# Decode that ends with a small weight slice, padded down rows, shifted differences on GpSimd, and new instruction orders

## The chip, the cores and the metric

The kernel runs on one core of a Trainium2 chip. The metric is the device time of one execution in microseconds (us); lower is better. Times of the kernel before are given as the median of three runs, with lowest and highest. One execution was also profiled; every duration below is from that execution.

A core has a TensorE (PE in the profile, with the row PEld for its weight loads), a VectorE (DVE), a ScalarE (ACT), a GpSimd (POOL) and a queue engine SyncE (SP). Each works through its own list of instructions in the order of the program. Semaphores hold an instruction back until another engine has got far enough, and everything behind it on that engine waits too.

## The reference, cut to what matters

One macaron block on x of 2048 tokens by 256 channels, all in float32:

```
x = x + 0.5 * ffn(layernorm(x))          # "A" below
x = x + attn(layernorm(x))               # RWKV time mix, then channel mix ("M")
x = x + 0.5 * ffn(layernorm(x))          # "C" below

ffn(h):  w = lut[idx] for gate, up (688 x 256) and down (256 x 688), idx in 0..15
         down( silu(gate(h)) * up(h) )

attn(x): xn = layernorm1(x);  xx = xn shifted by one token
         k, v, r = (xn*m + xx*(1-m)) @ W for three m and W
         wkv: a scan over the tokens with running maximum, numerator, denominator
         x = x + (sigmoid(r) * wkv) @ Wo
         xn2 = layernorm2(x), shifted and mixed in the same way
         h = relu(ck @ Wck)^2  (1024 wide);  return x + sigmoid(cr @ Wcr) * (h @ Wcv)
```

The mix xn*m + xx*(1-m) is computed as xx + m*(xn - xx); the difference xn - xx is one subtraction over a chunk.

## The kernel before, in words

The tokens are cut in 8 chunks of 256 (`CT`). Channels or hidden units lie on the 128 partitions, and a chunk is a tile of 128 x 512 numbers for most elementwise work.

**Precision.** A matmul on plain float32 operands is run by TensorE in more passes than one on rounded operands (fp32r). For most weights the kernel therefore splits weight and activation into a rounded part (`_hi`) and the rest (`_lo`), and adds three cheap products: hi*hi, lo*hi and hi*lo. ScalarE rounds (`split_hi`, L734), GpSimd or VectorE subtracts (L1768, L1154). The first feed forward of the first four chunks, its down product and all 256 x 256 products of attention skip one or both of these splits.

**Decode.** The three index arrays arrive by DMA in nine slices (`ORDER`): six for gate and up (`gu`, the last with only 48 of 128 hidden units, 192 columns instead of 512) and three for down (`dn`). A slice of indices becomes weights by a tree: ScalarE makes eight leaves, each one of two lookup values by bit 0 of the index (`leaves_of`, L744), VectorE extracts the other bits (`take_mask`, L1166) and picks between leaves in three levels (`choose`, L1175), ScalarE writes the rounded weight (`weight_hi`) and VectorE the rest (`weight_lo`). The slice `dn 2` holds hidden units 512 to 687: 128 whole rows and 48 rows in a second tile.

**Early stage.** While the decode runs, chunks 0 to 3 go through the first feed forward in pairs ("quarters" of 512 tokens): `early_normalise` (ScalarE), `early_transposes` (TensorE), `early_z_hi` and `early_z_lo`, then for every slice `early_gate_up(k, q)` (12 products of 512 columns, 6 for the small slice), `early_silu`, `early_product`, and `early_down(k, c)` into one accumulator per chunk. The down product of `k = 5` uses 48 partitions, the others 128. In total 12 gate/up units and 24 down products.

**After it.** Chunks 4 to 7 go through the first feed forward (A tiles), and each chunk in turn through time mix, wkv scan, output product (`att_out`), channel mix (`ck`, `cv`, `cr`) and the last feed forward (C tiles). Rounds 3 to 6 are a loop body `steady(it)`, the same on each engine; the rounds before and after are written out, call by call, per engine. This order by hand is the only planner: nothing is reordered later. The stretch between the early stage and the steady rounds is called the fill here.

**Around the change.** `time_dx` and `channel_dx` (L1348, L1370) are the shifted differences, on VectorE. `down(s, c, it)` takes tiles p = 0, 1, 2: for each it waits for the rounded hidden tile (`a_hh`), and for the rest (`lo_of`), then a last product with `w_tail` adds the 48 rows. `last(d)` adds the result to x and SP writes the chunk out. `keep_warm` stands in the code and is not called.

## Time and profile before

| | us |
|---|---|
| median of 3 runs (lowest, highest) | 413.2 (413.1, 413.87) |
| the profiled execution | 412.37 |
| its span, first to last instruction | 410.6 |
| PE busy | 376.8 (92%) |
| DVE busy | 328.1 (80%) |
| ACT busy | 285.9 (70%) |
| POOL busy | 206.4 (50%) |

The profiled execution is 0.83 below the median, and 1.77 of it lies outside the span. PE is busy when any product is under way, so its idle time is where it waited for operands. "Idle before, releaser" in a row of the trace is how long the engine stood still before an instruction and whose signal ended that. A time that starts a row is counted from the start of the span.

### The profile page before, as it was taken

What the parts mean: (1) busy time and instruction counts of PE and PEld (TensorE: products, weight loads), DVE (VectorE), ACT (ScalarE), POOL (GpSimd) and SP (SyncE); (2) the same over time, 40 slices, a digit from 0 to 9 for tenths busy, and PEclk for the clock granted to TensorE, in tenths of its full rate; (3) what the DMA queues carried; (4) which work ended last, traced back from release to release, by engine and by line L of the source; (5) the groups of instructions that cost most, each with busy time, mean ns of one, the idle gap of its engine ahead of it and who ended that gap; (6) DMA issues with size and microseconds to landing.
All of it is one profiled execution on the core that took longest, in us unless ns stands there. A gap on an engine that the chain in (4) does not pass through costs nothing. (4 is left out here: it accounts for less than half of the span.)

```text
span 410.6 us, 7550 instructions
## 1 busy us (share of the span) xinstructions
PE 376.8 (92%) x2644; PEld 349.8 (85%) x2644; DVE 328.1 (80%) x586; ACT 285.9 (70%) x514; POOL 206.4 (50%) x284
## 2 busy tenths in 40 slices
PE   0287899998989999999999999999999999999996
PEld 0165788688988989999999999999999999999995
DVE  3999999635789989988989998998998999673422
ACT  5999997945686874874777686586497496536322
POOL 5400000596844563394567649539547555835333
PEclk9999999999999999999999999999999999999999
DMA  7910001120000000000000000000000000000000
GB/s 204 290 47 1 2 0 66 64 77 3 2 0 2 0 2 1 2 2 0 2 26 2 2 26 2 2 26 2 0 15 15 0 2 26 2 2 26 2 27 26
DMA packets 10245, 10.21 MB, mean 25 GB/s; under 512 B 1456, under 2 KB 8800, under 8 KB 10208
## 3 DMA queue, kind: packets, MB, share of 16 engines
q1 hardware_dynamic: 10208, 9.74, 7.5%
...
## 5 line engine op out<-in xcount | busy, mean ns | idle before, releaser
L1768 POOL TENSOR_TENSOR hid_lo<-hval,hid_hi 128x512 fp32r<-128x512 f32 x56 | 75.1, 1347 | 45.6 <-ACT hid_hi L734 45.5
L397 PE MATMUL gu<-z_hi,w_gu_hi 128*128 128x256 f32 (+1 forms) x264 | 68.0, 289 | 2.4 <-issue 1.2
L397 PE MATMUL gu<-z_hi,w_gu_lo 128*128 128x256 f32 (+1 forms) x264 | 65.1, 278 | 0.0
L734 ACT CAST hid_hi<-hval 128x512 fp32r<-128x512 f32 x68 | 41.8, 618 | 30.1 <-DVE hval L1250 21.2
L397 PEld LDWEIGHTS gu<-z_hi,w_gu_hi 128*128 128x128 f32 (+1 forms) x264 | 49.3, 187 | 3.4 <-issue 1.6
L744 ACT ACTIVATE leaf<-bits,lutb,lutd 128x512 f32<-128x512 int32 (+1 forms) x69 | 48.7, 776 | 3.4 <-DVE bits L1161 3.3
L397 PEld LDWEIGHTS gu<-z_hi,w_gu_lo 128*128 128x128 f32 (+1 forms) x264 | 49.3, 187 | 0.3
L397 PE MATMUL gu<-z_lo,w_gu_hi 128*128 128x256 f32 (+1 forms) x264 | 44.2, 278 | 0.1
L397 PEld LDWEIGHTS gu<-z_lo,w_gu_hi 128*128 128x128 f32 (+1 forms) x264 | 36.3, 187 | 0.3 <-DVE z_lo L1154 0.3
L397 PE MATMUL gu<-cmk_hi,w_ck_hi 128*128 128x256 f32 x128 | 35.1, 307 | 0.0
L1260 DVE TENSOR_TENSOR hval<-sil,gu 128x512 f32<-128x512 f32 x32 | 21.6, 678 | 13.9 <-POOL hid_lo L1768 9.9
L397 PE MATMUL gu<-w_down_hi,hid_hi 128*128 128x256 f32 x120 | 31.3, 291 | 1.2 <-DVE hval L1253 1.2
L1775 POOL TENSOR_TENSOR w_down_lo<-w_dr,w_down_hi 128x512 fp32r<-128x512 f32 x2 | 2.5, 1266 | 59.1 <-ACT w_down_hi L734 59.1
L397 PE MATMUL gu<-cmk_hi,w_ck_lo 128*128 128x256 f32 x128 | 31.5, 279 | 0.0
L397 PE MATMUL bankC<-w_cv_hi,hid_hi 128*128 128x256 f32 x128 | 31.4, 280 | 0.0
L397 PE MATMUL bankC<-w_cv_lo,hid_hi 128*128 128x256 f32 x128 | 31.0, 278 | 0.0
L397 PE MATMUL gu<-w_down_lo,hid_hi 128*128 128x256 f32 x120 | 30.2, 282 | 0.0
L888 ACT ACTIVATE sil<-gu 128x512 f32<-128x512 f32 x32 | 18.9, 592 | 14.9 <-PE gu L397 14.7
L880 ACT ACTIVATE sil<-gu 128x512 f32<-128x512 f32 x24 | 14.3, 596 | 18.9 <-PE gu L397 18.7
L1317 DVE RECIPROCAL kv_m<-n 128x256 f32<-128x256 f32 x16 | 27.1, 1727 | 0.1
L1250 DVE TENSOR_TENSOR hval<-sil,gu 128x512 f32<-128x512 f32 x24 | 16.3, 679 | 13.6 <-ACT sil L880 11.4
L1731 POOL TENSOR_TENSOR veps<-mv,eps 128x2 f32<-128x2 f32 x20 | 5.6, 278 | 39.8 <-DVE mv L1236 39.7
...
## 6 DMA issues: line engine op xcount, KB each, us to landing
...
```

Source lines behind the costliest of these rows:

```text
L397: mm = pe.matmul(o, l, m, start=first, stop=last, skip_group_check=True)
L734: return act.copy(dst, src)
L744: ins = act.activation(leaves[n % 2][:, j, 0:cols(n)], bit0[n % 2][:, 0:cols(n)], ACT.Identity, bias=lutb[:, 2 * j:2 * j + 1], scale=lutd[ ...
L880: act.activation(sil[:, SLOTS[i]], flat(gate), ACT.Silu).then_inc(a_sil[s], 1)
L888: act.activation(sil[:, SLOTS[TILES.index(("M", g))]], flat(ck_bank(g)), ACT.Relu).then_inc(a_rl, 1)
L1250: dve.tensor_tensor(h, g, flat(up), ALU.mult).then_inc(v_h[s], 1)
L1260: dve.tensor_tensor(hval[:, q], sil[:, q], flat(ck_bank(g)), ALU.mult).then_inc(v_h2, 1)
L1317: dve.reciprocal(kv_m[:, f], n2[:, f]).then_inc(v_rc, 1)
L1731: pool.tensor_tensor(veps[:, k], mv[:, k, :, 1], eps[:, 0:TT], ALU.add).then_inc(g_ve[k], 1)
L1768: pool.tensor_tensor(hid[1][:, hid_pair(tile)], whole, hid[0][:, hid_pair(tile)].bitcast(F32), ALU.subtract).then_inc(lo_of(stage, p, 1)[0 ...
L1775: pool.tensor_tensor(w_down[1][:, at], w_dr[:, at], w_down[0][:, at].bitcast(F32), ALU.subtract).then_inc(g_dlo, 1)
```

## The change

Seven edits.

1. In `ORDER` the slice `gu 5` (192 columns) is decoded last and `dn 2` before it.
2. The 48-row tile of `dn 2` is written with all 128 rows, the others multiplied by zero (`rows`, a 0/1 column made by GpSimd at the start); all early down products then use 128 partitions.
3. `time_dx` and `channel_dx` move from VectorE to GpSimd, and the mixes wait for semaphores.
4. In the last `down` (chunk 7) tile p = 2 is one float32 product of the unsplit hidden tile with unsplit weights, instead of three products on split parts; ScalarE and GpSimd split only its 48-row part.
5. `keep_warm(8)` and `keep_warm(5)` are called at the end of TensorE's list: 13 products of 256 columns into a bank that is not read again.
6. The loads of the channel-mix weights share three semaphores instead of six.
7. The written-out orders of TensorE, ScalarE, VectorE and GpSimd and the bodies of `steady` are new.

```
@@ -278,7 +280,7 @@
                 need(eng, *done(stage, p, c + 1))
 
 
-        ORDER = [("gu", 0), ("gu", 1), ("dn", 0), ("gu", 2), ("gu", 3), ("dn", 1), ("gu", 4), ("gu", 5), ("dn", 2)]
+        ORDER = [("gu", 0), ("gu", 1), ("dn", 0), ("gu", 2), ("gu", 3), ("dn", 1), ("gu", 4), ("dn", 2), ("gu", 5)]
         NSL = len(ORDER)
...
@@ -370,12 +372,12 @@
             sp.wait_ge(a_whi, NSL - 1)
             sp.wait_ge(v_wlo, lows(NSL - 2))
             for k in range(KC):
-                sp.dma_start(raw_ck[:, k], wck[:, k]).then_inc(l_late[k], 16)
-            sp.dma_start(raw_cv[0], wcv[:, 0:2]).then_inc(l_late[KC], 16)
+                sp.dma_start(raw_ck[:, k], wck[:, k]).then_inc(l_late[0], 16)
+            sp.dma_start(raw_cv[0], wcv[:, 0:2]).then_inc(l_late[1], 16)
 
             sp.wait_ge(p1_dn, EARLY * KI)
             for k in range(1, KH // 2):
-                sp.dma_start(raw_cv[k], wcv[:, 2 * k:2 * k + 2]).then_inc(l_late[KC + k], 16)
+                sp.dma_start(raw_cv[k], wcv[:, 2 * k:2 * k + 2]).then_inc(l_late[2], 16)
             for d in range(NC):
                 sp.wait_ge(v_out, d + 1)
...
@@ -416,10 +418,11 @@
                          [h[0:rows, ka, t * P:(t + 1) * P] for h in acts], "acts")
                         for kw, ka in tiles for t in range(TT)]
 
-            def keep_warm(count, bank):
-
+            def keep_warm(count):
+
+                pe.wait_ge(v_x2, NC)
                 for _ in range(count):
-                    pe.matmul(bank[:, 0, :], w_gu[0][:, 0:P], w_gu[0][:, P:P + CT], start=True, stop=True, skip_group_check=True)
+                    pe.matmul(bankA[:, 0, :], w_gu[0][:, 0:P], w_gu[0][:, P:P + CT], start=True, stop=True, skip_group_check=True)
 
 
...
@@ -455,11 +458,10 @@
                 n = slice_of("dn", k // 2)
                 pe.wait_ge(a_whi, n + 1)
                 u = unit(slice_of("gu", k), c * CT // QT)
-                rows = P if k < FULL else ILAST
                 pe.wait_ge(v1_h, u + 1)
                 need(pe, v1_zl, c + 1 if k == 0 else 0)
                 whole((k == 0, k == KI - 1),
-                      [(acc[c][:, t, :], hid1[0:rows, k % 2, c * CT + t * P:c * CT + (t + 1) * P], w_dr[0:rows, k, :])
+                      [(acc[c][:, t, :], hid1[:, k % 2, c * CT + t * P:c * CT + (t + 1) * P], w_dr[:, k, :])
                        for t in range(TT)]).then_inc(p1_dn, 1)
 
             pe.wait_ge(g_ident, 2)
...
@@ -529,6 +531,14 @@
                 need(pe, g_dlo, IP * (c == 0))
                 need(pe, a_dhi, (IP + 1) * (c == 0))
                 for p in range(IP):
+                    if (s, c, p) == (1, NC - 1, IP - 1):
+
+                        pe.wait_ge(v_h[1], upto(IP, p, c + 1))
+                        q = SLOTS[TILES.index(("C", p))]
+                        whole((False, False), [(down_bank[1][:, t, :], hval[:, q, t * P:(t + 1) * P], w_dr[:, FULL - 1, :])
+                                               for t in range(TT)])
+                        pe.wait_ge(*lo_of("C", p, c + 1))
+                        continue
                     pe.wait_ge(a_hh[s], upto(IP, p, c + 1))
                     at = [(k, hid_at("AC"[s], k)) for k in (2 * p, 2 * p + 1) if k < FULL]
                     product((p == 0, False), [lo_of("AC"[s], p, c + 1)], tok(down_bank[s], w_down, hid, at))
...
@@ -727,6 +737,8 @@
             gate_up(("C", 1), 7, 9)
             gate_up(("C", 2), 7, 9)
             down(1, 7, 10)
+            keep_warm(8)
+            keep_warm(5)
 
         @block.scalar
         def _(act):
...
@@ -749,6 +761,12 @@
             def weight_hi(n):
 
                 act.wait_ge(v_sel, 3 * (n + 1))
+                if ORDER[n] == ("dn", IP - 1):
+
+                    act.wait_ge(g_rows, 2)
+                    split_hi(w_dr[:, FULL - 1], leaves[n % 2][:, 0, 0:C])
+                    act.activation(w_dr[:, FULL], leaves[n % 2][:, 0, C:], ACT.Identity, scale=rows[:, 0:1]).then_inc(a_whi, 1)
+                    return
                 for to, tree in split_of(n, 0):
                     ins = split_hi(to, tree)
                 ins.then_inc(a_whi, 1)
...
@@ -800,7 +818,7 @@
             def split_late_raws(n0, n1):
                 for n in range(n0, n1):
                     raw, hi, _ = raws[n]
-                    act.wait_ge(l_late[n], 16)
+                    act.wait_ge(*((l_late[0], 16 * KC) if n < KC else (l_late[1], 16) if n == KC else (l_late[2], 16 * (KH // 2 - 1))))
                     split_hi(hi, raw).then_inc(a_raw, 1)
 
             def normalise(k, c, dst, src, free):
...
@@ -896,7 +914,10 @@
                 values = hval[:, SLOTS[TILES.index(tile)]].rearrange("p (a b) -> p a b", a=2)
                 if stage != "M" and p == IP - 1:
                     need(act, g_zero, 1)
-                    split_hi(hid[0][:, hid_pair(tile)], values)
+                    if (stage, c) == ("C", NC - 1):
+                        split_hi(hid[0][0:ILAST, hid_pair(tile).start + 1], values[0:ILAST, 1])
+                    else:
+                        split_hi(hid[0][:, hid_pair(tile)], values)
                     split_hi(hid_tail[stage][HIROW:HIROW + ILAST], values[0:ILAST, 1]).then_inc(done, 1)
                 else:
                     split_hi(hid[0][:, hid_pair(tile)], values).then_inc(done, 1)
...
             early_gate_up(1, 0)
+            early_gate_up(1, 1)
...
-            early_normalise(0)
...
+            early_normalise(0)
+            leaves_of(1, (1, 0))
+            weight_hi(0)
...
 
             def early_residual(c):
-                dve.wait_ge(p1_dn, EARLY * (KI - 2) + 2 * c + 2)
+                dve.wait_ge(p1_dn, EARLY * (KI - 1) + c + 1)
                 dve.scalar_tensor_tensor(xs[:, c], acc[c][:], 0.5, xs[:, c], ALU.mult, ALU.add).then_inc(v1_x1, 1)
...
+                dve.wait_ge(g_dx2, c + 1)
                 mix_whole(cmix[:, j], xn2, dxc, ("cmr", "cmk")[j]).then_inc(v_cm, 1)
...
+                dve.wait_ge(g_dx1, b + 1)
                 mix_whole(mix[:, j], xn1, dx, ("tmk", "tmv", "tmr")[j]).then_inc(v_xm, 1)
-
-            def time_dx(b):
-                dve.wait_ge(a_xn1, b + 1)
-                need(dve, v_xm, 3 * b)
-                dve.tensor_tensor(dx[:], xn1[:, :, 1:CT + 1], xn1[:, :, 0:CT], ALU.subtract).then_inc(v_dx1, 1)
-                dve.wait_ge(v_dx1, b + 1)
...
-            def channel_dx(c):
-                dve.wait_ge(a_xn2, c + 1)
-                need(dve, v_cm, 2 * c)
-                dve.tensor_tensor(dxc[:], xn2[:, :, 1:CT + 1], xn2[:, :, 0:CT], ALU.subtract).then_inc(v_dx2, 1)
-                dve.wait_ge(v_dx2, c + 1)
-
...
+            pool.memset(rows[:], 1.0).then_inc(g_rows, 1)
+            pool.wait_ge(g_rows, 1)
+            pool.affine_select(out=rows[:], in_=rows[:], compare_op=ALU.is_ge, fill=0.0, base=ILAST - 1,
+                               pattern=[[0, 1]], channel_multiplier=-1).then_inc(g_rows, 1)
...
-                    pool.tensor_tensor(hid[1][:, at], whole[:, 0], hid[0][:, at].bitcast(F32), ALU.subtract)
+                    if (stage, c) != ("C", NC - 1):
+                        pool.tensor_tensor(hid[1][:, at], whole[:, 0], hid[0][:, at].bitcast(F32), ALU.subtract)
                     pool.tensor_tensor(tail[0:ILAST], whole[0:ILAST, 1], hid[0][0:ILAST, at + 1].bitcast(F32),
                                        ALU.subtract).then_inc(lo_of(stage, p, 1)[0], 1)
...
+            def time_dx(b):
+                pool.wait_ge(a_xn1, b + 1)
+                need(pool, v_xm, 3 * b)
+                if b == 0:
+                    pool.wait_ge(p1_gu, NQ * KI)
+                pool.tensor_tensor(dx[:], xn1[:, :, 1:CT + 1], xn1[:, :, 0:CT], ALU.subtract).then_inc(g_dx1, 1)
+
+            def channel_dx(c):
+                pool.wait_ge(a_xn2, c + 1)
+                need(pool, v_cm, 2 * c)
+                pool.tensor_tensor(dxc[:], xn2[:, :, 1:CT + 1], xn2[:, :, 0:CT], ALU.subtract).then_inc(g_dx2, 1)
+
...
 
             def steady(it):
                 a, b, c, f, d = it + AHEAD, it, it - 1, it - 2, it - 3
-                both(c)
                 rsqrt(3, f)
+                channel_dx(c)
                 denominator(b)
-                normed(b)
                 hidden_lo(("M", 0), c)
                 hidden_lo(("M", 1), c)
+                both(c)
+                hidden_lo(("M", 2), c)
+                normed(b)
                 rsqrt_double(b + 1)
-                hidden_lo(("M", 2), c)
                 hidden_lo(("M", 3), c)
                 hidden_lo(("C", 0), f)
+                time_dx(b + 1)
                 rsqrt(2, b)
                 hidden_lo(("C", 1), f)
                 hidden_lo(("C", 2), f)
@@ -1819,53 +1839,59 @@
             first_leaves()
             early_rsqrt(0)
             early_rsqrt(1)
...
```

Of the written-out orders the rows of three places stand below, before and after.

ScalarE at the start of decode. `leaf` are the eight leaves of a slice (11 rows in one are slices 0 and 1), `z_tok` and `hval` with `xs` the normalised first and second pair of chunks, `z0q_hi` their rounded transposes by accumulator, `w_gu_hi` the rounded weight of a slice. Before:

```order
L744 ACTIVATE leaf<-bits,lutb,lutd 128x512 x2
L763 ACTIVATE z_tok<-xs,nbias,rstd 128x256 x2
L763 ACTIVATE hval<-xs,nbias,rstd 128x256 x2
L744 ACTIVATE leaf<-bits,lutb,lutd 128x512 x4
L734 CAST z0q_hi<-bankT 128x2x256
L734 CAST z0q_hi<-bankA 128x2x256
L744 ACTIVATE leaf<-bits,lutb,lutd 128x512 x2
L763 ACTIVATE z_tok<-xs,nbias,rstd 128x256 x2
L763 ACTIVATE hval<-xs,nbias,rstd 128x256 x2
L744 ACTIVATE leaf<-bits,lutb,lutd 128x512 x2
L734 CAST w_gu_hi<-leaf 128x512
```

The same place of the changed kernel:

```order
L756 ACTIVATE leaf<-bits,lutb,lutd 128x512 x11
L781 ACTIVATE z_tok<-xs,nbias,rstd 128x256 x2
L781 ACTIVATE hval<-xs,nbias,rstd 128x256 x2
L756 ACTIVATE leaf<-bits,lutb,lutd 128x512 x2
L746 CAST w_gu_hi<-leaf 128x512
L810 ACTIVATE wdec<-par 128x2
L746 CAST z0q_hi<-bankT 128x2x256
L756 ACTIVATE leaf<-bits,lutb,lutd 128x512 x8
L746 CAST z0q_hi<-bankA 128x2x256
L781 ACTIVATE z_tok<-xs,nbias,rstd 128x256 x2
L781 ACTIVATE hval<-xs,nbias,rstd 128x256 x2
```

The first rounded weight moved ahead, and all eight leaves of the third slice now stand before the second normalisation.

ScalarE in the fill, around the first chunk's wkv exponentials. `sil` are the SiLUs of the A tiles of chunk 5, `ex` the exponentials and what prepares them, ACT_TABLE_LOAD a switch between the sets of functions. Before:

```order
L880 ACTIVATE sil<-gu 128x512
L734 CAST hid_hi<-hval 128x512
L882 ACTIVATE sil<-gu 128x256
L883 ACTIVATE sil<-gu 48x256
L840 ACTIVATE ex<-ng 128x512
L841 ACTIVATE ex<-ng 128x512
L843 ACT_TABLE_LOAD
L843 ACTIVATE ex<-ex 128x1024
```

The same place of the changed kernel:

```order
L858 ACTIVATE ex<-ng 128x512
L859 ACTIVATE ex<-ng 128x512
L861 ACT_TABLE_LOAD
L861 ACTIVATE ex<-ex 128x1024
L746 CAST hid_hi<-hval 128x512
L865 ACTIVATE ex<-ng,upw 128x256
L866 ACTIVATE ex<-ng,nupw 128x256
L869 ACTIVATE ex<-ex 128x1024
L898 ACT_TABLE_LOAD
L898 ACTIVATE sil<-gu 128x512
L900 ACTIVATE sil<-gu 128x256
L901 ACTIVATE sil<-gu 48x256
```

The second and third SiLU of chunk 5 moved behind both groups of exponentials and two table loads.

TensorE at the end of its list: the last tiles of `down` for chunk 7. Before:

```order
L397 MATMUL gu<-w_down_lo,hid_hi 128x256
L397 MATMUL gu<-w_down_hi,hid_lo 128x256 x4
L397 MATMUL gu<-w_down_hi,hid_hi 128x256
L397 MATMUL gu<-w_down_hi,hid_lo 128x256 x2
L403 MATMUL gu<-w_tail,hid_lo 128x256 x4
```

The same place of the changed kernel:

```order
L399 MATMUL gu<-w_down_lo,hid_hi 128x256
L399 MATMUL gu<-w_down_hi,hid_lo 128x256 x4
L405 MATMUL gu<-w_dr,hval 128x256 x2
L405 MATMUL gu<-w_tail,hid_lo 128x256 x4
L425 MATMUL bankA<-w_gu_hi 128x256 x13
```

The six products of tile p = 2 are now two, on `hval` and `w_dr`, and the 13 filler products stand last.

## Rows read from the trace of the kernel before

**Rows 1.** Early, fill, rounds, tail: length, busy PE, PEld, DVE, ACT, POOL; then PEclk.

```profile
13.16:84.29 71.13, 60.22 (x244) 46.28 (x244) 63.05 (x96) 65.45 (x105) 11.90 (x12) 1.00 0.17 56
84.29:198.37 114.08, 109.43 (x815) 103.41 (x815) 92.75 (x174) 76.61 (x143) 68.00 (x99) 1.00 0.03 8
198.37:389.22 190.85, 190.26 (x1450) 183.77 (x1449) 160.74 (x285) 128.50 (x240) 112.28 (x146) 1.00 0.03 10
389.22:410.60 21.38, 16.91 (x140) 16.26 (x138) 5.14 (x9) 6.47 (x14) 7.34 (x8) 0.96 0.08 25
```

**Rows 2.** What PE waited for: us in total, times, longest.

```profile
PE gu L450 <- DVE hid L1206: 2.2, 2, 1.8
...
PE gu L397 <- issue: 1.2, 2, 0.8
PE gu L397 <- DVE hval L1253: 1.2, 1, 1.2
...
PE bankA L403 <- DVE ng L1321: 0.2, 1, 0.2
```

**Rows 3.** The order of time of PE, early: start, us, line, operation.

```profile
20.23 1.12 PE L432 MATMUL bankB<-ident,z_tok 128*128 128x128 f32 x4 [5.13 <-ACT hval L763]
...
22.15 2.07 PE L450 MATMUL gu<-z0q_hi,w_gu_hi 128*128 128x512 f32 x4
...
27.43 1.18 PE L450 MATMUL gu<-z0q_hi,w_gu_hi 128*128 128x512 f32 x4 [0.22 <-ACT z0q_hi L734]
...
46.88 1.28 PE L450 MATMUL gu<-z0q_hi,w_gu_hi 128*128 128x512 f32 x4
...
57.12 1.09 PE L450 MATMUL gu<-z0q_hi,w_gu_hi 128*128 128x512 f32 x4
...
59.90 1.02 PE L403 MATMUL bankT<-w_dr,hid 128*128 128x256 f32 x4
60.76 1.03 PE L403 MATMUL bankA<-w_dr,hid 128*128 128x256 f32 x4
...
75.82 2.19 PE L403 MATMUL bankT<-w_dr,hid 128*128 128x256 f32 x8 [0.51 <-ACT w_dr L734]
77.94 2.19 PE L403 MATMUL bankA<-w_dr,hid 128*128 128x256 f32 x8
```

**Rows 4.** The order of time of ACT, early.

```profile
9.54 1.52 ACT L744 ACTIVATE leaf<-bits,lutb,lutd 128x512 f32<-128x512 int32 x2 [0.47 <-DVE bits L1161]
10.96 1.07 ACT L763 ACTIVATE z_tok<-xs,nbias,rstd 128x256 f32<-128x256 f32 x2
...
12.93 2.91 ACT L744 ACTIVATE leaf<-bits,lutb,lutd 128x512 f32<-128x512 int32 x4
15.75 0.56 ACT L734 CAST z0q_hi<-bankT 128x512 fp32r<-128x512 f32 x1
```

**Rows 5.** The order of time of DVE, one choice of the first level.

```profile
19.16 2.45 DVE L1175 COPY_PREDICATED leaf<-bits,leaf 128x2048 f32<-128x2048 int32 x1
```

**Rows 6.** Two stretches of ACT: first exponentials with their table load, second exponentials.

```profile
110.47:113.88 3.41, 3.38 (x5) 1.00 0.02 5
115.41:118.12 2.71, 2.68 (x6) 1.00 0.00 0
```

**Rows 7.** The order of time in the tail, POOL, PE and DVE.

```profile
404.85 0.74 POOL L1764 TENSOR_TENSOR hid_lo<-hval,hid_hi 128x256 fp32r<-128x256 f32 x1 [1.39 <-ACT hid_lo L734]
...
406.32 0.50 PE L397 MATMUL gu<-w_down_hi,hid_lo 128*128 128x256 f32 x2 [0.76 <-POOL hid_lo L1765]
...
407.34 0.69 DVE L1375 SCALAR_TENSOR_TENSOR xs<-gu,xs 128x512 f32<-128x512 f32 x1 [3.63 <-PE gu L403]
```

**Rows 8.** The order of time of POOL and DVE, one multiply and two equal sums.

```profile
119.89 1.62 POOL L1801 TENSOR_TENSOR kv_m<-kv_m,ex 128x512 f32<-128x512 f32 x1
...
120.39 1.67 DVE L1307 TENSOR_TENSOR ng<-ng,n 128x512 f32<-128x512 f32 x1
...
283.39 0.71 DVE L1307 TENSOR_TENSOR ng<-ng,n 128x512 f32<-128x512 f32 x1
```

626 lines of the change are left out of this document (326 added, 300 removed).

## The prediction

> **What bounds the kernel now.** I read the page first: PE is busy for 376.8 of the 410.6 us span, so a gain must either close one of PE's gaps or take work off it. The table of stages says where the gaps are [rows 1]. In the rounds, 198.37 to 389.22, PE is busy 190.26 of 190.85 us: almost nothing is left there, whatever the other engines do. The fill, 84.29 to 198.37, has 4.65 us of idle time. The early stage has 10.91 us, 5.13 of them before its second group of transposes and 0.22 before the second unit [rows 3], so at most 5.56 later. The tail has 4.47 us. The waits by releaser [rows 2] say that the gaps after the early stage are small and scattered: the three largest groups come to 1.2 to 2.2 us. Last I read the early order of time [rows 3, 4], since there the decode on ACT and DVE, not PE, gives the pace. A gain of some per cent is therefore out of reach; the question is whether several terms of about one microsecond add up or cancel. A difference under 0.2% (0.83 us) cannot be told from no change here. Everything below is summed against the profiled execution's 412.37 us; the median of the runs is 0.83 above that.
>
> **Early stage: +0.7.** The written order on ACT puts more decode ahead of the first products. From 9.54 on [rows 4] ACT has, without a gap: 16 leaves, at 0.705 each (2.82 for four, 12.93 to 15.75), 11.28 us; two normalise groups at 1.97 (10.96 to 12.93), 3.94 us; one rounded weight at 0.5 (the row of 0.56 less its overlap with the next), the decay at 0.1, two rounded transposes, 0.94. That ends at 26.3. The second transposes and their way to the first gate/up take 1.92 now (20.23 to 22.15), so the first unit starts at about 28.3 instead of 22.15: +6.2. Its 12 products took about 5.1 (22.15 to 27.43 less the wait of 0.22) [rows 3]; I keep this, so they end at 33.4. A SiLU and a rounded transpose follow on ACT before the second unit, which starts at 34.7 instead of 27.43: +7.3.
>
> What is given back: the next twelve leaves (8.46), a SiLU and a rounded weight bring ACT to 44.1; then one choice on VectorE at 2.4 [rows 5], the rest of the weight and a product at about 0.6 each: PE begins unit (2,0) (third slice, first pair) at 47.9, where it now begins at 46.88. Most of the 7.3 is thus regained from waits that PE has today. From there PE does not wait by my walk, with little slack: the weight of slice 3 is ready at 55.1 and wanted at 55.2, the small slice at 76.1 and wanted at 76.8. Two down products, 0.86 each [rows 3], are still to be done at 47.9 that are done at 46.88 today: 1.7 more. Against this the wait of 0.51 at 75.82 goes, since the small slice no longer blocks the end, and the padding saves 0.39 for each of four chunks: a pair of downs of 128 and 48 rows takes 2.12 (75.82 to 77.94), and two of 128 rows 1.73. That is the step that costs nothing and saves 1.56. Sum: +1.0 + 1.7 − 0.5 − 1.6 = +0.6, and +0.1 for rounding of the steps, so the A tiles begin at about 85.0 instead of 84.29.
>
> Bounds: if nothing but the padding gives anything back, 7.3 − 1.6 = +5.7. If every later wait of PE goes, 7.3 − 5.6 − 1.6 = +0.1; and the first twelve products run there at a granted clock of 1.00 (mean of the stage) [rows 1] and yet take 5.1, where 57.12 to 59.90 shows 2.78 for twelve [rows 3]. If they start late enough to run like the later ones, another 2.3 goes: −2.2. I take +0.7, near the low end, since the walk goes instruction by instruction along rows that exist.
>
> **Fill: −0.1.** Some of today's waits go and others come. In the new order the transposes for the first time mix stand ahead of the first A down and wait for the residual's normalise, about 2.0 (today 1.2 for a product on DVE [rows 2] and a shorter one there). The A down of chunk 5 waits for SiLUs that now stand on ACT behind both groups of exponentials: 3.41 and 2.71 [rows 6], a cast at 0.5 and the table load back, about 1.2 (3.41 less two activations at 0.56 and one of twice that). These 7.9 us are covered by two mixes, half a gate/up and a group of transposes on PE, some 6 us: a wait of about 2. Smaller waits for the residual, the first output product and `cr` come to 1.3. Together 5.3 minus what overlaps them, against the 4.65 that the stage has now; the products are the same. By my walk the first steady round starts within 0.3 us of where it would without this. Bounds: −4.65 (no wait left) and +5.4 (the new waits added to today's). I take −0.1.
>
> **Rounds: −0.25.** All of PE's idle time there is 0.59 [rows 1], of which 0.2 is a wait for the wkv result on DVE [rows 2]. Moving one time mix ahead of `ck` gives both more slack. Bounds 0 and −0.59.
>
> **Shifted differences on GpSimd: 0.** Sixteen sums leave DVE (0.71 each when undisturbed, the row at 283.39) and come to POOL (a 128x512 multiply took 1.62 there beside DVE work) [rows 8]. In the rounds DVE is busy 84% and POOL 59% [rows 1], so the work fits; the time hides behind PE as long as the first mix of a round has 2 us of slack, which it has by the walk. What waits behind a late difference is the mix on DVE, then PE's time mix.
>
> But the two engines disturb each other: while POOL's multiply ran, 119.89 to 121.51, DVE's sum from 120.39 took 1.67 and ended with it, where the same sum takes 0.71 elsewhere [rows 8]. So each difference on POOL can cost DVE up to 1.0. The Trainium skill, SBUF — State Buffer, section "SBUF: two separate sides", says that VectorE and GpSimd share a port pair under an exclusive lock, so that a two-input operation of the one waits wholly for the other. The row agrees (1.67 against 0.71), and by the rule the move would cost time where the summed busy time of both engines lies near the round's; that is the second rival below.
>
> **Tail: −0.95.** Today the last down waits 0.76 for GpSimd's rest of tile p = 2, whose first subtraction starts at 404.85 and is followed by a small one; the last add comes at 407.34 [rows 7]. With two float32 products on the unsplit tile this chain shrinks to the 48-row part: cast and one small subtraction, ready at about 405.3, while PE does the two products of 0.86 from 404.85 on; then the tail products, 0.48, and the add at 406.4. Bounds: 0 (the float32 pair takes what it saves) and −1.2. The 13 filler products, at 0.12 each, end some 1.6 us after PE's last product, while the add, the store and its landing take longer (407.34 to 410.6 now): 0, at worst +0.1. Shared load semaphores: the first split waits for two loads more, but these loads are issued with it; 0, at worst +0.7.
>
> **Sum.** 0.7 − 0.1 − 0.25 + 0 − 0.95 = −0.6: 411.8 for an execution like the profiled one, and 412.6 against the median, which is no change by the bound above.
>
> **Rivals.**
> R1, slower: the late start is not paid back. The decode chain of slices 2 and 3 misses PE, because ACT's leaves wait for bits or buffers that today's order hides. For it speaks the slack of 0.1 at slice 3; against it that ACT has no gap in my walk and needs none. If half of the 5 us to be regained is missed, +2.5 us: 415.1 with the other terms unchanged. It decides from the point where unit (2,0) starts more than 1 us after 47.9.
> R2, slower: the port lock. POOL's differences stop DVE for two times 1.2 per round, less the 1.38 that DVE saves, 1.0 later per round; beyond the slack half of it in each of five rounds, +2.5: 415.1 too. Against it: the stage's PE idle is 0.59 today though POOL is busy 59%.
> R3, faster: the fill's order works better than my walk, and half of the 4.65 us goes: −2.5, 410.1.
> R4, it does not do what it says: the float32 pair saves nothing in the tail (+0.95: 413.5), or padded rows bring no shorter pair (+1.6: 414.2).
>
> **How the numbers follow.** Forecast 0.42 (its own range 411.5 to 413.9), in it faster 0.15, same 0.25, slower 0.02. R1 0.18, slower. R2 0.07, slower. R3 0.24; of it 0.22 faster, 0.02 same. R4 0.09, same. Together faster 0.37, same 0.36, slower 0.27. The range 410.0 to 415.3 reaches from R3's time to just past R1's and R2's; beyond it lie the far bounds of the early stage and the fill, held at 2 in 10.
>
> **What would show it.** First gate/up at 28.3, second unit at 34.7, unit (2,0) at 47.9, the first A transposes at 85.0; pairs of early downs all at 1.73 and none with 48 rows; a wait of about 2 us before the A down of chunk 5; PE's idle in the rounds still under 0.6; DVE's sums beside POOL's differences longer than 0.71; the last add less than 1 us after PE's last tile. I am wrong in the early stage if unit (2,0) starts after 49, in the fill if its idle is under 3 or over 6, and as a whole if the median lies outside 410.0 to 415.3.

## The result: slower by 5.6 us

| | before | after |
|---|---|---|
| median (lowest to highest), us | 413.2 (412.31 to 413.87) | 418.77 (418.37 to 419.18) |
| ratio, 95% interval | | 1.0132 (1.0116 to 1.0148) |
| profiled execution, us | 412.37 | 418.95 |
| its span, us | 410.6 | 417.2 |

The forecast was 412.6 with a range of 410.0 to 415.3; the measured time lies outside it. The spans differ by 6.6 us, all of it before the last add, which starts at 413.96 instead of 407.34; behind the add both need 3.2 to 3.3.

The stages after, cut where [rows 1] cuts them (length, busy time and count of PE, PEld, DVE, ACT and POOL, granted clock, DMA share, GB/s):

```profile
16.69:86.59 69.90, 58.30 (x244) 47.16 (x245) 60.98 (x94) 60.82 (x101) 9.40 (x14) 1.00 0.13 44
86.59:201.94 115.35, 108.42 (x815) 104.12 (x814) 89.75 (x168) 79.96 (x146) 72.25 (x100) 1.00 0.03 8
201.94:396.53 194.59, 193.03 (x1451) 185.21 (x1449) 150.36 (x276) 129.40 (x241) 121.87 (x156) 1.00 0.03 9
396.53:417.20 20.67, 18.46 (x151) 17.95 (x149) 5.14 (x9) 6.11 (x14) 6.05 (x6) 1.00 0.08 26
```

The early stage ends 2.3 later (86.59 against 84.29). The fill takes 115.35 instead of 114.08, +1.27, and PE stands still for 6.93 us in it (4.65 before). The four steady rounds take 134.86 (201.94 to 336.80) instead of 132.33 (198.37 to 330.70), +2.53. From their end to the last add it is 77.16 instead of 76.64, +0.52. Together 6.6.

The terms of the prediction stand on the cut of [rows 1]. By it the loss is +2.30 in the early stage, +1.27 in the fill, +3.74 in the rounds up to the last transposes (194.59 instead of 190.85), and −0.71 in the tail (20.67 instead of 21.38).

At two points the profiled execution of the changed kernel is not the usual one. The transposes of the A tiles start at 86.59 in it; in six traces of versions with the same early stage (e1, e2, e5, e7, e9, e14) they start at 84.62 to 86.02. And its granted clock is 1.00 all through the fill, while four traces with the same fill (e1, e5, e9, e14) show 0.99 there and a fill of 116.81. So some of the early loss is the draw of one execution, and the fill can lose 1.46 more than this one shows.

The early stage on PE, in order of time, answers to [rows 3]:

```profile
28.85 2.06 PE L453 MATMUL gu<-z0q_hi,w_gu_hi 128*128 128x512 f32 x4
35.08 1.17 PE L453 MATMUL gu<-z0q_hi,w_gu_hi 128*128 128x512 f32 x4 [1.26 <-ACT z0q_hi L746]
48.33 1.17 PE L453 MATMUL gu<-z0q_hi,w_gu_hi 128*128 128x512 f32 x4 [0.29 <-DVE hid L1227]
79.49 0.71 PE L453 MATMUL gu<-z0q_hi,w_gu_lo 128*112 128x512 f32 x2 [1.10 <-DVE w_gu_lo L1175]
85.73 1.03 PE L405 MATMUL bankC<-w_dr,hid 128*128 128x256 f32 x4
86.59 0.60 PE L478 MATMUL bankT<-ident,z_tok 128*128 128x128 f32 x4
99.85 0.63 PE L478 MATMUL bankT<-ident,z_tok 128*128 128x128 f32 x4 [3.44 <-DVE z_lo L1175]
119.82 0.39 PE L399 MATMUL gu<-w_down_hi,hid_hi 128*128 128x256 f32 x1 [1.85 <-DVE hval L1274]
```

The late start and its return run as forecast (28.85, 35.08 and 48.33 against 28.3, 34.7 and 47.9). What was not in the forecast are the wait of 1.10 in the small slice, which now comes last, and the 3.44 ahead of the first time-mix transposes, where 2.0 was expected. The row of 1.85 is the A down of chunk 5, forecast as "about 2".

What DVE and POOL did shortly before these two waits:

```profile
76.79 2.53 POOL L1781 TENSOR_TENSOR w_down_lo<-w_dr,w_down_hi 128x512 fp32r<-128x512 f32 x2
77.04 2.40 DVE L1175 TENSOR_TENSOR w_gu_lo<-leaf,w_gu_hi 128x96 fp32r<-128x96 f32 x2 [0.52 <-ACT w_gu_hi L746]
95.22 1.63 DVE L1235 TENSOR_SCALAR wdec<-wdec 128x2 f32<-128x2 f32 x1
95.54 1.27 POOL L1774 TENSOR_TENSOR hid_lo<-hval,hid_hi 128x512 fp32r<-128x512 f32 x1
```

An operation on 128x2 numbers takes 1.63 us, and two on 128x96 take 2.40. Both end within 0.15 of a POOL operation on 128x512. It is the effect of [rows 8], on other operations than the one that the prediction looked at.

One round, in order of time on POOL, PE and ACT, up to the transposes of the next chunk:

```profile
248.36 1.20 POOL L1817 TENSOR_TENSOR kv_m<-ex,state 128x512 f32<-128x512 f32 x1 [7.46 <-DVE state L1311]
249.64 1.62 POOL L1819 TENSOR_TENSOR kv_m<-kv_m,ex 128x512 f32<-128x512 f32 x1
251.23 3.12 POOL L1774 TENSOR_TENSOR hid_lo<-hval,hid_hi 128x512 fp32r<-128x512 f32 x2
254.31 1.72 POOL L1803 TENSOR_TENSOR xs<-y,xs 128x512 f32<-128x512 f32 x1
255.99 1.30 POOL L1774 TENSOR_TENSOR hid_lo<-hval,hid_hi 128x512 fp32r<-128x512 f32 x1
257.27 1.11 POOL L1810 TENSOR_SCALAR y<-xs,scale,shift 128x256 f32<-128x256 f32 x2
...
259.90 1.02 POOL L1757 TENSOR_TENSOR scale<-veps,mhalf 128x4 f32<-128x4 f32 x1
260.30 1.89 PE L405 MATMUL bankA<-w_sq,ng 128*128 128x256 f32 x8
...
261.23 1.10 ACT L830 ACTIVATE z_tok<-xs,shift,scale 128x256 f32<-128x256 f32 x2 [1.04 <-POOL shift L1760]
262.38 0.66 PE L478 MATMUL bankT<-ident,z_tok 128*128 128x128 f32 x4 [0.20 <-ACT z_tok L830]
```

From 248.36 to 261.2 POOL is never idle for more than 0.2 us. Behind its eight large operations for other purposes come, among small ones that are left out here, the scale and shift that ACT needs for z_tok; ACT waits 1.04 for them and PE waits for ACT. The trace puts only 0.20 of idle time ahead of the transposes. But from the start of the eight products before them to the start of the transposes it is 2.08 here, and 1.72 in e5 below, where PE waits for nothing at this place: 0.36 are lost in the round, though the "busy" column is nearly full. (In the old kernel the eight take 1.54, 257.68 to 259.22, but there gate/up products follow them and not transposes.) The ends of products are modelled; what is sure is the distance between starts. One round of each kernel, the old and the new:

```profile
231.21:264.20 32.99, 32.94 (x250) 31.65 (x249) 30.34 (x54) 23.39 (x45) 20.75 (x28) 1.00 0.03 9
```

```profile
235.64:269.23 33.59, 33.39 (x251) 31.95 (x250) 27.82 (x52) 23.63 (x45) 22.64 (x30) 1.00 0.03 9
```

DVE has 2.5 us less to do in a round and POOL 1.9 more, and the round is 0.60 longer.

The end of the kernel, which answers to [rows 7]:

```profile
412.25 0.73 POOL L1771 TENSOR_TENSOR hid_lo<-hval,hid_hi 48x256 fp32r<-48x256 f32 x1 [0.85 <-ACT hid_lo L746]
412.42 1.03 PE L405 MATMUL gu<-w_dr,hval 128*128 128x256 f32 x4
413.10 0.82 PE L405 MATMUL gu<-w_tail,hid_lo 128*128 128x256 f32 x4
413.96 0.69 DVE L1386 SCALAR_TENSOR_TENSOR xs<-gu,xs 128x512 f32<-128x512 f32 x1 [2.64 <-PE gu L405]
```

From the point at which tile p = 2 begins to the add it is 1.54 (412.42 to 413.96), where the old chain took 2.49 from POOL's first subtraction (404.85 to 407.34): a gain of 0.95, as forecast.

### The profile page after: what moved, and what is told of

Its sections match the earlier page's. It is cut to its first block and busy times, and to the rows that moved or that the text cites. A ratio compares the mean times of both kernels' runs of the same rounds, so it can differ in the third digit from the quotient of the medians.

```text
span 417.2 us, 7597 instructions
## 1 busy us (share of the span) xinstructions
PE 378.2 (91%) x2655; PEld 354.5 (85%) x2655; DVE 316.0 (76%) x570; ACT 287.9 (69%) x517; POOL 220.2 (53%) x301
## 5 line engine op out<-in xcount | busy, mean ns | idle before, releaser
L399 PE MATMUL gu<-z_hi,w_gu_lo 128*128 128x256 f32 (+1 forms) x264 | 66.2, 281 | 0.0
L1736 POOL TENSOR_TENSOR veps<-mv,eps 128x2 f32<-128x2 f32 x20 | 4.7, 234 | 78.3 <-ACT z_tok L830 42.7
L1817 POOL TENSOR_TENSOR kv_m<-ex,state 128x512 f32<-128x512 f32 x8 | 9.6, 1194 | 40.8 <-DVE state L1311 33.7
```

Source lines behind the costliest of these rows:

```text
L399: mm = pe.matmul(o, l, m, start=first, stop=last, skip_group_check=True)
L1736: pool.tensor_tensor(veps[:, k], mv[:, k, :, 1], eps[:, 0:TT], ALU.add).then_inc(g_ve[k], 1)
L1817: pool.tensor_tensor(kv_m[:], ex[:, 2], state[:, 2, :, 0:CT], ALU.mult).then_inc(g_d1, 1)
```

## The experiments

Unless another kernel is named, the diff is against the changed kernel. Kernels sent together share the runs of the kernel before; ratios are against those, with 95% intervals.

### What makes the rounds longer: the order on GpSimd

**e1_pool_order.** `both` (x plus its output) behind `channel_dx`, the rest of the tile M2 behind the rsqrt.

```
+                both(c)
...
-                both(c)
-                hidden_lo(("M", 2), c)
...
+                hidden_lo(("M", 2), c)
```

> Queue theory: in the steady rounds the transposes of the next chunk wait for a normalisation whose scale GpSimd computes behind ten other steps that run without a gap; with the sum both(c) taken ahead of denominator(b) and hidden_lo(M 2) put behind rsqrt_double(b+1), the scale is ready about 3.0 us earlier in each round. The eight output products then take 1.54 instead of 2.08 us from start to start and a round 33.0 instead of 33.6: 2.2 to 2.6 us less in all, 416.3. Lock theory (the differences on GpSimd stop VectorE, whatever GpSimd's order): the rounds keep 33.6 us, 418.8.

Measured 420.09, ratio 1.0160 (1.0146 to 1.0174). The wait at the transposes is gone, but the rounds got longer (34.31, 33.95, 33.95, 34.41, against 33.70, 33.59, 33.55, 34.02). The reason is in the order of time of POOL, DVE and PE:

```profile
241.16 1.29 POOL L1803 TENSOR_TENSOR xs<-y,xs 128x512 f32<-128x512 f32 x1
241.30 2.62 DVE L1346 SCALAR_TENSOR_TENSOR cmix<-dxc,par,xn 128x256 f32<-128x256 f32 x4 [0.27 <-POOL dxc L1797]
252.48 0.39 PE L399 MATMUL gu<-z_hi,w_gu_hi 128*128 128x256 f32 x1 [0.53 <-DVE hval L1281]
```

The channel mixes take 2.62 beside POOL's sum; in the changed kernel, with nothing beside them, they take 1.67. Everything on DVE is then late by one, and PE waits 0.53 further on. The move cured one place and hurt another.

**e5_both_after_mix.** The same, but POOL starts `both` only when DVE has done the mixes.

```
+                pool.wait_ge(v_cm, 2 * (c + 1))
+                both(c)
```

> As the run with GpSimd's new order, with one wait more: the sum both(c) starts only when VectorE has finished the channel mixes. Theory (queue order and port together): in the run before it the transposes no longer waited, but both(c) ran beside the mixes, which took 2.62 instead of 1.67 us, and the delay came out as a wait of 0.53 at the gate and up tile. Beside the scans the sum costs VectorE nothing: a round takes 33.0 to 33.1 us, 2.2 us less in all than the changed kernel, 416.6. Rival: GpSimd has too much work in this stretch in any order, and a round stays at 33.6 or more: 418.8 to 420.

Measured 416.99, ratio 1.0120 (1.0099 to 1.0142). The rounds are 33.39, 33.17, 33.16 and 33.75, together 133.47 instead of 134.86: 1.4 of the 2.53 come from the place of two operations in POOL's queue, and from what runs beside them. This is read from the rounds of the two traces; the ratios, 1.0120 here and 1.0132 for the changed kernel, do not differ beyond their intervals. The place of the wait, and one round:

```profile
259.49 1.89 PE L405 MATMUL bankA<-w_sq,ng 128*128 128x256 f32 x8
261.21 0.60 PE L478 MATMUL bankT<-ident,z_tok 128*128 128x128 f32 x4
```

```profile
234.82:267.99 33.17, 33.17 (x251) 32.03 (x250) 28.32 (x52) 23.46 (x45) 22.26 (x30) 1.00 0.03 9
```

No wait of PE is left in it, and it is still 0.18 longer than before's 32.99. That remainder is taken up under e16.

**e2_dx_vector.** The differences back on DVE, in the changed kernel's orders.

```
+            def time_dx(b):
+                dve.wait_ge(a_xn1, b + 1)
...
+                dve.tensor_tensor(dx[:], xn1[:, :, 1:CT + 1], xn1[:, :, 0:CT], ALU.subtract).then_inc(g_dx1, 1)
```

> All shifted differences back on VectorE, nothing else moved. Lock theory: rounds go back to 33.0 us, 2.5 us less, 416.3. Queue theory: nothing gained in the rounds, since no difference stands in the chain of GpSimd that ends late, and VectorE reaches the scans up to 0.4 us later in each round, so GpSimd's chain starts later: 418.8 to 420.5.

Measured 422.59, ratio 1.0222 (1.0207 to 1.0237): slower by another 3.8, with rounds of 33.94, 33.88, 33.84 and 34.55, together 136.21 instead of 134.86, and a fill of 117.93 instead of 115.35. So the move to GpSimd is not what costs time; in this order of the other operations it helps, more in the fill than in the rounds. The second rival, in the version of the prediction, falls.

### What the lock costs in the early stage and the fill

**e3_decay_early.** The operation on 128x2 (`constants`) is put ahead of an earlier step on DVE.

```
+            constants()
...
-            constants()
```

> The three tiny operations on the decay (128x2) go ahead of the statistics in the early stage, where VectorE waits anyway. Theory of the fill: the first of them took 1.63 us at 95.22, ending with GpSimd's subtraction at 96.8, and held the product and the rest z_lo for which PE waits 3.44 us at 99.85; without it that wait shrinks by 1.0 to 1.5 and the time by about 1.2, to 417.6. Rival: the wait is set by the order on PE (transposes ahead of the A down) and by ScalarE, and the time stays within 0.3 of 418.8.

Measured 417.61 (415.69 to 418.65), ratio 1.0091 (1.0068 to 1.0115). Order of time of DVE and PE:

```profile
81.13 0.16 DVE L1235 TENSOR_SCALAR wdec<-wdec 128x2 f32<-128x2 f32 x1
98.32 0.63 PE L478 MATMUL bankT<-ident,z_tok 128*128 128x128 f32 x4 [2.23 <-DVE z_lo L1175]
```

0.16 instead of 1.63, and PE's wait is 2.23 instead of 3.44. The 1.21 between them is nearly the 1.27 by which the fill was longer, and 2.23 is near the 2.0 that the prediction had for this wait.

**e4_down_lo_wait.** POOL waits for the small slice's rest before its own subtractions of the down weights.

```
+            pool.wait_ge(v_wlo, lows(NSL - 1))
```

> GpSimd's two subtractions for the down weights wait for the rest of the small gate and up slice. Lock theory at this place: VectorE's two 128x96 subtractions take 0.43 instead of 2.40 us, PE's wait of 1.10 us in the small slice goes, and the first A transposes come 1.1 us earlier: 417.7. Rival: the end of decode is late by itself (ScalarE and VectorE work through 9 slices), the wait stays and moves to the choice of the last slice, 418.8; or the 0.7 us later start on GpSimd makes the first A down late, 419.3.

Measured 418.49 (414.44 to 420.57), ratio 1.0107 (1.0065 to 1.0149). The subtraction takes 0.43 and the wait of 1.10 is gone:

```profile
75.31 0.43 DVE L1175 TENSOR_TENSOR w_gu_lo<-leaf,w_gu_hi 128x96 fp32r<-128x96 f32 x2 [0.51 <-ACT w_gu_hi L746]
```

The A transposes start at 83.56. But the time hardly moved, and its executions lie 6 us apart. The windows show why: here the same two groups of products behind the waits in the fill, in e4 and then in the changed kernel:

```profile
97.55:103.33 5.78, 5.78 (x33) 5.78 (x32) 1.67 (x4) 4.87 (x8) 3.59 (x10) 0.58 0.01 3
119.25:124.43 5.18, 5.18 (x30) 5.18 (x31) 3.73 (x8) 4.80 (x9) 2.93 (x4) 0.67 0.00 0
```

```profile
100.23:103.87 3.64, 3.64 (x34) 3.64 (x32) 1.09 (x3) 3.61 (x7) 2.38 (x3) 1.00 0.02 5
119.82:123.48 3.66, 3.66 (x31) 3.66 (x31) 3.19 (x8) 3.60 (x7) 2.94 (x4) 1.00 0.00 0
```

The granted clock is 0.58 and 0.67 of 2.4 GHz, that is half of it for most of the stretch, and the same products take 5.78 and 5.18 instead of 3.64 and 3.66. What came just before are waits of PE, 3.43 and 1.83. The two executions with a mean clock of 1.00 took 414.44 and 415.55, the three with a mean of 0.988 took 419.6 to 420.6.

### The order of the fill

**e7_down_first.** The first A down ahead of the transposes that wait, and one gate/up tile ahead of the first time mix.

```
-            transposes(1, 0, z12_tok, (a_xn1, 1))
...
-            time_mix(0, 0)
+            transposes(1, 0, z12_tok, (a_xn1, 1))
...
+            time_mix(0, 0)
```

> The changed kernel with three calls on TensorE put back in the order of before, at one place: down(0,0) ahead of transposes(1,0), and one gate and up tile ahead of the first time mix. Theory: PE's wait of 3.44 us at 99.85 falls to 1.2 and some 0.4 behind it, the A tiles of chunk 5 run 1 to 1.5 us earlier, and the fill is 1.3 us shorter: 417.5. It also takes away the long idle time ahead of products that ran at a granted clock of 0.79 and 0.60 in two of the runs so far. Rival: the mixes behind the transposes come later by as much, and PE waits at the time mix instead: 418.8.

Measured 428.54, ratio 1.0382 (1.0357 to 1.0407). The wait moved and grew:

```profile
104.97 1.68 DVE L1346 SCALAR_TENSOR_TENSOR mix<-dx,par,xn 128x256 f32<-128x256 f32 x4 [6.33 <-POOL dx L1792]
106.56 0.69 DVE L1246 SCALAR_TENSOR_TENSOR xs<-gu,xs 128x512 f32<-128x512 f32 x1
107.35 0.55 PE L399 MATMUL gu<-z_hi,w_gu_hi 128*128 128x256 f32 x1 [4.65 <-issue]
```

DVE's list has the mix ahead of the residual sum. With the transposes later the mix is late, the residual stands behind it, and PE's next gate/up needs the bank that the residual empties: 4.65, and 3.75 more at 126.27. **e8_combined** has this order with e3, e4 and e5 as well.

> The changed kernel with four repairs together: GpSimd's order in the rounds with the wait for the mixes, the decay operations early, the down weights' subtractions behind the small slice, and down ahead of the transposes in the fill. If they add (2.2 + 0.5 + 1.1 + 1.3, the second partly inside the fourth): 413.7, about the kernel before, with the gains of the padding and the last tile used up by the fill. If the gains run into the next wait: 415 to 416.

Measured 425.07, ratio 1.0312 (1.0287 to 1.0337), with the same 4.65.

**e9_control, e10_three_repairs.** e9 is the changed kernel once more; e10 has e3, e4 and e5 without e7.

> The changed kernel once more, unaltered, on the chip of the three runs beside it, since the kernel before measured between 412.2 and 413.4 on the chips used so far: 417.8 to 419.5. If PE's granted clock is 1.00 in this execution as in the first, the wait of 3.44 us does not by itself lower it; if it is below, the wait can.

> The changed kernel with the three repairs that held: GpSimd's order in the rounds with the wait for the mixes (1.4 us in the trace), decay operations early (1.2), the down weights' subtractions behind the small slice (1.1). If they add: 415.0. If one runs into another's wait: 416 to 417. If the shorter waits in the fill also keep PE's clock up in all executions, the spread goes below 1 us.

The control measured 419.4, ratio 1.0177 (1.0156 to 1.0199). Its trace has the same wait of 3.44, and a granted clock of 0.79 over 96 to 104, where the first trace of the same kernel has 1.00: the wait can be followed by a lower clock and need not be. e10 measured 414.76 (412.53 to 415.65), ratio 1.0049 (1.0029 to 1.0069). The three repairs are worth 4.6 us. The execution of e10 at a clock of 1.00 took 412.53; in the profiled one the second wait of the fill, 1.83 again, was followed by a stretch at a lower clock:

```profile
115.34:120.50 5.16, 5.16 (x30) 5.16 (x31) 3.75 (x8) 4.80 (x9) 2.94 (x4) 0.67 0.00 0
```

**e11_down_residual** and **e12_silu_first** change the order of e10: e11 is e7's order with the residual ahead of the mixes on DVE; e12 puts the SiLUs ahead of the exponentials at the second wait, on four engines, as the old kernel has it.

```
-            residual(0)
...
+            residual(0)
```

```
-            wkv_exps(0, 0)
-            wkv_exps(0, 1)
-            silu(("A", 2), 1, -2)
...
+            silu(("A", 2), 1, -2)
+            wkv_exps(0, 0)
...
+            wkv_exps(0, 1)
```

> The three repairs, and down(0,0) ahead of the transposes on TensorE as in the run that lost 10 us, but now with residual(0) ahead of the two mixes on VectorE. Theory: there the gate and up tile waited 4.65 us for the residual, which stood on VectorE behind mixes that wait for GpSimd, ScalarE and those same transposes; with the residual first that wait is under 0.5, and the time within 1 us of the three repairs alone: 414 to 416. Rival: the order down, transposes is slow by itself in this kernel: over 418.

> The three repairs, and at the second place of the fill the order of before on four engines: the SiLUs of chunk 5 ahead of the exponentials, its products ahead of the scans, the third gate and up tile and the transposes ahead of the second and third time mix. Theory: PE's wait of 1.85 us at 119.8 comes from the bare chain gate/up, SiLU, product, bank free; with two time mixes (3.3 us) between, it is under 0.4, and the fill 1.5 us shorter: 413.5. Rival: the exponentials come 2 us later and the first output product waits for them instead: 415 or more.

e11 measured 418.02, ratio 1.0131 (1.0107 to 1.0156): the 4.65 is gone, but PE waits 3.11 later.

```profile
117.87 0.39 PE L399 MATMUL gu<-w_down_hi,hid_hi 128*128 128x256 f32 x1 [3.11 <-DVE hval L1274]
```

e12 measured 418.76, ratio 1.0148 (1.0132 to 1.0164): the wait at the A down falls from 1.85 to 0.32, and one of 3.94 comes behind it.

```profile
125.66 0.55 PE L399 MATMUL gu<-z_hi,w_gu_hi 128*128 128x256 f32 x1 [3.94 <-issue]
```

Three orders of the fill were tried (e7 and e8 share one), each against a wait that the trace showed, and each lost more at another place than it won.

**e13_fill_the_gap.** e10 with 14 and 12 products into an unread bank at the two waits.

```
+            def fill_gap(count, sem_, value):
+
+                pe.wait_ge(sem_, value)
+                for _ in range(count):
+                    pe.matmul(bankA[:, 0, :], w_gu[0][:, 0:P], w_gu[0][:, P:P + CT], start=True, stop=True, skip_group_check=True)
...
+            fill_gap(14, v1_x1, 2)
...
+            fill_gap(12, v_ng, 1)
```

> The three repairs, and products into a bank that is not read (14 and 12 of 256 columns) on PE at its two waits in the fill. Theory (the long wait lowers the clock of what follows): the granted clock stays at 1.00 in all executions, the spread falls under 1 us and the median to the fastest execution of the three repairs, 412.5 against 414.8. Rival (the clock falls for another reason): 414.8, with executions at 0.996 as before. If the products delay the real ones: 415 to 416 with a clock of 1.00.

Measured 413.35 (412.33 to 414.2), ratio 1.0012 (0.9998 to 1.0026), and the granted clock was 1.00 in all 12 executions (and in all 7 of e17, which has the same products). The order of time on PE, and the window that answers to the one of e10:

```profile
93.39 1.91 PE L432 MATMUL bankA<-w_gu_hi 128*128 128x256 f32 x14
95.87 0.63 PE L484 MATMUL bankT<-ident,z_tok 128*128 128x128 f32 x4 [0.57 <-DVE z_lo L1183]
115.80 0.38 PE L399 MATMUL gu<-w_down_hi,hid_hi 128*128 128x256 f32 x1 [0.41 <-DVE hval L1282]
```

```profile
115.80:119.45 3.65, 3.65 (x30) 3.65 (x31) 3.18 (x8) 3.59 (x7) 2.99 (x4) 1.00 0.00 0
```

The operands come no sooner (1.91 of products and 0.57 of waiting, against 2.23 in e3), but PE is not idle while it waits for them, and the products behind them take 3.65 instead of 5.16. By the two ratios this is 0.37%, 1.5 us.

### The end

**e14_no_filler** leaves out the 13 products of edit 5; **e15_old_ending** is e13 with the old kernel's order behind the rounds on four engines.

```
-            keep_warm(8)
-            keep_warm(5)
```

> The changed kernel without the 13 filler products at its end. They end about 1.7 us before the last store has landed, so nothing changes: 418.4 to 419.4, as the changed kernel. Rival: they hold up the end of the program or keep the clock, and the time moves by over 0.8 us.

> As the run with products in the waits, and behind the rounds the written order of before on TensorE, ScalarE, VectorE and GpSimd (the two differences there stay on GpSimd). The changed kernel takes 1.2 us longer from the end of the rounds to the last transposes: if the order is the cause, 1 us less than the run beside it, 411.5; if the wait for the last wkv result stays, the same as that run.

e14: 418.23, ratio 1.0142 (1.0113 to 1.0171), no difference from the changed kernel beyond the intervals: no cost and no gain of the products shows, as forecast. e15: 415.67, ratio 1.0063 (1.0040 to 1.0085), slower than e13 by 2.3. From the end of the rounds to the last transposes it takes 62.25 with 2.51 of idle time on PE, e13 59.65 with 0.80. Three of the waits, of 0.77, 0.49 and 0.25, are in the old order alone; the longest, shown here, is 0.67 in e13:

```profile
355.94 2.00 PE L405 MATMUL bankA<-w_sq,ng 128*128 128x256 f32 x8 [1.00 <-DVE ng L1350]
```

So the new order behind the rounds is a gain here, beside differences that stay on GpSimd, and the loss found there is not of its making.

### Padding alone, and the place of a column

**e6_pad_merge.** The old kernel with only the padded rows (edit 2) and the unsplit last tile (edit 4).

```
+        rows = sb("rows", [1])
...
+                    act.activation(w_dr[:, FULL], leaves[n % 2][:, 0, C:], ACT.Identity, scale=rows[:, 0:1]).then_inc(a_whi, 1)
```

> The kernel before with two parts alone: the padded down rows, and the last tile of down for chunk 7 on unsplit operands; no order, slice, difference or filler is changed. Theory (these parts are sound, the orders lose): 1.1 us less at the end, and up to 1.56 us less in the early stage, of which part may turn into a wait for the last product: 410.8 to 411.8 against 413.4. Rival: the padding gains nothing where the kernel before has it, and only the end is left: 412.3; or neither shows: 413.4.

Measured 411.44, ratio 0.9981 (0.9971 to 0.9992): 0.8 gained, where the two edits should give some 2.5 (1.56 and 0.95). Three tiles of gate/up in the last part, the same products in each kernel (the counts differ by what is cut at the edges), in the kernel before, in the changed kernel and in e6:

```profile
381.62:389.22 7.60, 7.60 (x68) 7.60 (x67) 3.76 (x8) 3.31 (x6) 1.88 (x5) 1.00 0.01 2
```

```profile
388.69:396.53 7.84, 7.84 (x69) 7.84 (x67) 3.76 (x8) 3.15 (x6) 2.50 (x5) 1.00 0.01 2
```

```profile
381.23:389.06 7.83, 7.83 (x68) 7.83 (x67) 3.76 (x8) 3.38 (x6) 1.94 (x5) 1.00 0.01 2
```

PE is busy throughout, the clock is 1.00, and yet 7.83 or 7.84 against 7.60. What e6 shares with the changed kernel, and the old one lacks, is the column `rows`: 4 bytes in each partition, placed ahead of most buffers. In the built programs every buffer starts at a multiple of 32 bytes, so the column moves all that lie behind it by 32 (`z_hi` from 139968 to 140000), the large ones from multiples of 64 to odd multiples of 32. The weights lie ahead of it and stay where they were; the activations move. From the starts of successive products behind 84 us, gate/up products follow each other at 118.7 ns instead of 115.9, `ck` at 119.8 instead of 117.7, `cv` at 116.8 instead of 115.4, and the downs at 118.4 instead of 119.6. The gate/up distance is within 0.2 of 118.7 in all sixteen traces with the column.

**e16_rows_inside, e17_gap_rows, e18_after_rows.** e6, e13 and the changed kernel with `rows` in 4 bytes of another buffer that are not used, so that what lay behind the column moves back by 32 bytes.

```
-        rows = sb("rows", [1])
+        rows = xn1_[:, 2 * CT + 15:2 * CT + 16]
```

> The kernel before with padding and merged last tile, the column rows now in unused elements of xn1, so that all other buffers lie where before has them. Address theory: gate and up products back at 115.9 ns, ck at 117.7, cv at 115.4; over 792, 384 and 384 products 3.5 us less PE time, less 0.4 for down, of which 1.5 to 2.5 shows: 2.2 to 3 us faster than before, about 410.5. Rival: the rates belong to the chip or the execution, and it stays 0.8 us faster, 412.4.

> The three repairs with products in the waits, and rows in the unused elements. Address theory: the same rates, 2 to 3 us less than the run without it (1.0012 of before): 411. Rival: no change, 413.4.

> The changed kernel with this alone. Address theory: 1 to 3 us less, 416 to 418, less than in the other two since its rounds wait for GpSimd (33.6 us each, not PE's products). Rival: 418.8.

| | with its own column | inside another buffer |
|---|---|---|
| before + edits 2 and 4 | 411.44, 0.9981 (0.9971 to 0.9992) | 410.96, 0.9948 (0.9935 to 0.9961) |
| e13 | 413.35, 1.0012 (0.9998 to 1.0026) | 411.87, 0.9966 (0.9953 to 0.9979) |
| changed kernel | 418.77, 1.0132 (1.0116 to 1.0148) | 416.99, 1.0114 (1.0087 to 1.0141) |

The same three tiles in e16:

```profile
381.39:388.90 7.51, 7.51 (x69) 7.51 (x67) 3.75 (x8) 3.32 (x6) 1.88 (x5) 1.00 0.01 2
```

The distances are back (115.4 to 116.0, 117.5 to 118.0, 114.7 to 115.3 and 119.5 to 119.7 ns in the three kernels). In the first two pairs the column costs 0.33% and 0.46%, 1.4 and 1.9 us; in the third the intervals overlap. The two columns of the table are from different batches, and between batches the ratio of the changed kernel itself went from 1.0132 to 1.0177 (e9), so the distances, which every trace shows, are the firmer evidence. The versions with `rows` inside another buffer ran on one chip alone; the kernel before, at 413.18, was not faster on it than on others. Three steady rounds, from transposes to transposes, are 100.84 in the changed kernel, 99.73 in e5, 99.14 in e17 (203.67 to 304.51, 203.15 to 302.88, 199.56 to 298.70) and 98.94 before: what e5 left of the rounds' loss is mostly this. e16, the old kernel with two of the seven edits and the column out of the way, has the lowest ratio of all versions: it beats both kernels.

## Why the prediction was wrong

The largest miss is the term of the rounds, put at −0.25 with 0 as its worst and measured at +3.74: the prediction took it that a new order can only remove waits there, and did not price the work put ahead of others on POOL, nor the place of a new buffer. The early stage and the fill failed on one cause each that was shown, short operations of DVE held up beside POOL's. The terms one by one:

**Early, forecast +0.7, measured +2.3.** The walk along ACT held to 0.6 us at each point, the late start was paid back, and the first rival falls. All pairs of downs take two times 0.86 and no 48-row form is left, so the padding does what the fourth rival doubted. The step that failed is "the small slice at 76.1 and wanted at 76.8": its rest was ready at 79.4, because I gave the subtraction its undisturbed duration without asking what POOL does beside it. That is 1.10, shown by e4. Another 0.68 is a later landing of the first loads; the start of PE's first transposes varied from 15.38 to 16.69 among executions of the same code, so this may be the draw of one execution. The rest, some 0.5, was not split. The bound of −2.2 took the first twelve products to run at a clock of 1.00. But the first clock record in the old kernel's trace is at 26.6 us, and in the new one's at 33.1; the 1.00 that the windows give for the time before stands on no record. The twelve took about 5.0 again (28.85 to 33.8), although they started 6.7 later.

**Fill, −0.1, measured +1.27.** The two main waits stand where I put them. The first is 3.44 instead of 2.0, and 1.2 of it is the 128x2 operation that waited out a POOL operation (e3). The waits that the prediction lists come to 5.3 against 4.65, which is +0.65; for the −0.1 in the sum no row is given. The idle time of 6.93 is over the 6 that I had named as the mark of an error, and the third rival, a faster fill, falls with it.

**Rounds, −0.25, measured +3.74: +2.53 in the four steady rounds, +1.21 from their end to the last transposes.** The bounds, 0 and −0.59, were wrong: they came from the idle time there is, as if the new order could only take waits away. PE's idle time there is 1.56 now, where under 0.6 was forecast. I had checked the slack of the differences in POOL's new queue and not that of what stands behind them, the scale and shift for the next chunk. 194.59 becomes 193.17 in e5 and 192.96 in e13, which have the repair: 1.4 to 1.6 is this. It becomes 191.91 in e17: 1.05 is the place of the buffers. The last 1.06, to 190.85, was not split; 0.80 of it lies behind the rounds (59.32 in e17, 58.52 before), with a wait of 0.76 for the last wkv result, where the old kernel has 0.16.

**Differences on GpSimd, 0.** The move itself is a gain of 3.8 in this order (e2). Beside the sixteen moved differences, 1.03 to 1.05 each, no two-input operation of DVE took over 0.69, so the sign "DVE's sums beside POOL's differences longer than 0.71" did not come; hence the second rival's mechanism was named and its place was not. The rule that I cited (the Trainium skill, SBUF — State Buffer, "SBUF: two separate sides") fits what happened elsewhere: 2.40 against 0.43, 1.63 against 0.16, 2.62 against 1.67. The first two end with a GpSimd operation; the third is a group of four, and GpSimd's sum lies beside the first of them. I weighed it for the moved operations alone, and read [rows 8] wrongly in one point: the sum did not end with the multiply but 0.55 behind it (120.39 and 1.67 is 122.06, against 121.51), as if it had waited and then run. The cost came on short operations of DVE on which PE was waiting, and they had been moved beside POOL's work by the new order.

**Tail, −0.95; fillers, 0.** Right in mechanism and size for the last tile (1.54 against 2.49) and for the fillers (e14). From the last transposes to the last add it is 17.43 instead of 18.12, a gain of 0.69, and 17.13 in e16, where the buffers lie as before: the slower gate/up products (0.24 for three tiles) take most of the difference.

**Not in the sum at all.** The column, whose place in memory I did not look at, and the clock: a longer wait of PE costs its own length and, in some executions, 1.5 to 2.1 us behind it.

**Slips of the working that change no term.** The chain of the fill is 7.8 and not 7.9, half of 4.65 is 2.3 and not 2.5, and the 1.2 and 1.38 of the second rival stand in no row; [rows 8] gives 0.96 and two times 0.71.

**Left open.** Why a displacement by 32 bytes changes the rate of products: only that the place does it is shown, not which of the moved buffers. The Trainium skill, SBUF — State Buffer, "Specifications (TRN2)", gives the memory cachelines of 16 bytes and says that each cross to a new line pays a penalty. That does not account for it: 32 bytes leave the place within such a line as it was, and yet the gate/up distance grew by 2.8 ns and that of the downs fell by 1.2. It is also open what decides whether the clock falls after a wait: it did in some executions of the same kernel and not in others.
